# The attention loop of a gated cross-attention and MoE kernel, in another order on all five engines

### Which function is being tuned?

```python
# x: (8, 256, 256) float32, ctx_1024: (8, 256, 256) float32; 8 heads of 32
x = x + jnp.tanh(g_xattn[0]) * _L0_xattn_ref(_layernorm(x), ctx_1024, Wq, bq, Wk, bk, Wv, bv, Wo, bo)
x = x + jnp.tanh(g_ffn[0]) * _L0_ffn_ref(_layernorm(x), Wg, W1, b1, W2, b2, W3, b3)

# _L0_xattn_ref(x, y): causal attention, queries from x, keys and values from y
q = _heads(x @ Wq.T + bq); k = _heads(y @ Wk.T + bk); v = _heads(y @ Wv.T + bv)
attn = softmax(einsum('bhqd,bhkd->bhqk', q, k) / sqrt(32) + causal)
out = concat_heads(einsum('bhqk,bhkd->bhqd', attn, v)) @ Wo.T + bo

# _L0_ffn_ref(x): 8 experts of width 512, each token goes to its best 2
gout = xt @ Wg.T; topv, topi = top_k(gout, 2); w = softmax(topv)
h = silu(xt @ W1[e].T + b1[e]) * (xt @ W2[e].T + b2[e])
out = sum over the 2 experts of w * (h @ W3[e].T + b3[e])
```

### What was edited?

All five streams are put in another order; the operations themselves stay the same. The second statistics become a function of their own, and the DMA helper `stack` takes one part (high or low) and its slots instead of all three transfers of q or k.

```diff
 SyncE (issues the DMAs)
+            def stack(which, part, slots, b, q):
 ...
                 if has(b - 2):
-                    row_store(b - 2)
+                    results(b - 2)
 ...
                     sp.sem_inc(stood_alone, 1)
-                    stack(0, q_stack[1 - q], b + 1, 1 - q)
-                    stack(1, k_stack[1 - q], b + 1, 1 - q)
+                    stack(1, HI, (0, 1), b + 1, 1 - q)
+                if has(b):
+                    shift(b, 1, q)
+                if has(b + 1):
+                    stack(1, LO, (2,), b + 1, 1 - q)
+                    stack(0, HI, (0, 2), b + 1, 1 - q)
+                    stack(0, LO, (1,), b + 1, 1 - q)
+                if has(b - 2):
+                    row_store(b - 2)
 ScalarE
             def step(b, q, r):
-                if has(b):
-                    v_out(b, q)
                 if has(b + 1):
                     y_high(b + 1, 1 - q, r + q)
+                if has(b - 1):
+                    split_chunk(b - 1, 2)
+                if has(b):
+                    split_chunk(b, 0)
+                if final(b):
+                    x2_high(b - 2)
                 if has(b):
                     shift_out(b, 0)
-                    split_chunk(b, 0)
-                if has(b - 1):
-                    ctx_high(b - 1, 0)
-                if has(b - 2):
+                if final(b):
                     x2_turn_out(b - 2)
                 if has(b):
                     split_chunk(b, 1)
+                if has(b - 2) and not final(b):
+                    x2_high(b - 2)
+                if has(b + 1):
+                    qk_high(1, b + 1)
+                if has(b - 1):
+                    ctx_high(b - 1, 0)
+                if has(b):
                     shift_out(b, 1)
                 if has(b + 1):
                     qk_high(0, b + 1)
+                if has(b):
+                    expo(b, 0)
+                if final(b):
+                    gate_exp(0)
+                if has(b - 2) and not final(b):
+                    x2_turn_out(b - 2)
                 if has(b - 1) and not final(b):
                     ctx_high(b - 1, 1)
                 if has(b + 1):
-                    qk_high(1, b + 1)
-                if has(b):
-                    expo(b, 0)
-                    if final(b):
-                        gate_exp(0)
-                    expo(b, 1)
-                    split_chunk(b, 2)
+                    v_out(b + 1, 1 - q)
                 if has(b + 2):
                     x_high(b + 2)
-                if has(b - 1) and not final(b):
-                    x2_high(b - 1)
+                if has(b):
+                    expo(b, 1)
+                if final(b):
+                    split_chunk(b, 2)
 GpSimd: w_low(b-1, 2) and x2_low(b-2) at the head of the step, ahead of w_low(b, 1), in place of
 w_low(b, 2) and x2_low(b-1) at its end; rstd(b-2, second) ahead of both
 TensorE
                 if has(b):
                     shift_turn(b, 0)
                     pe.wait_ge(max_done, b * HG + 1)
                     scores(b, 1, q)
-                if has(b - 2) and has(b):
+                if has(b + 1):
+                    k_mul(b + 1)
+                if has(b + 1):
+                    q_mul(b + 1)
+                if final(b):
+                    r_mul(b - 2)
+                if has(b):
+                    shift_turn(b, 1)
+                    pe.wait_ge(max_done, b * HG + 2)
+                    pe.wait_ge(shift_in[0], (b + 1) * 16)
+                    scores_t(b, 0, q)
+                if has(b - 2) and not final(b):
                     r_turn(b - 2)
                 if has(b - 1):
                     mix(b - 1, 1, 1 - q)
 ...
                 if has(b + 1):
-                    q_mul(b + 1)
-                if has(b - 2) and not final(b - 1):
+                    v_mul(b + 1)
+                if has(b - 2) and not final(b):
                     r_mul(b - 2)
 ...
                     scores_t(b, 1, q)
-                if has(b + 1):
-                    v_mul(b + 1)
+                if has(b - 1) and not final(b):
+                    o_mul(b - 1)
 VectorE
             def step(b, q, r):
+                if final(b):
+                    norm(b - 2, xn2, mv2, rs2, rstd2, xn2_done, x2h_done)
 ...
                 if has(b + 1):
                     x_turn_out(b + 1)
+                if has(b - 2) and not final(b):
+                    norm(b - 2, xn2, mv2, rs2, rstd2, xn2_done, x2h_done)
                 if has(b):
                     maxima(b, 1)
+                if has(b + 1):
+                    qk_low(1, b + 1)
+                if has(b - 1) and not final(b):
+                    context_low(b - 1, 0)
 ...
-                if has(b - 1):
-                    denominators(b - 1, 1)
-                    context_low(b - 1, 0)
-                    context(b - 1, 1)
                 if has(b + 1):
                     qk_low(0, b + 1)
-                if has(b - 1):
-                    context_low(b - 1, 1)
-                if has(b - 2):
-                    logit_out(b - 2)
-                if has(b + 1):
-                    qk_low(1, b + 1)
                 if has(b + 2):
                     row_stats(b + 2, st1, ln1_a)
                 if has(b - 1):
-                    residual(b - 1)
+                    denominators(b - 1, 1)
+                    context(b - 1, 1)
                 if has(b + 2):
                     mean_var(b + 2, st1, mv1, ln1_a, ln1_b)
+                    var_eps(b + 2, mv1, ve1, ln1_b, var1)
+                if has(b - 2):
+                    logit_out(b - 2)
                 if has(b - 1):
-                    dve.wait_ge(x1_done, b)
-                    dve.sem_inc(stood_alone, 1)
-                    row_stats(b - 1, st2, ln2_a)
 ...
+                    context_low(b - 1, 1)
                 if has(b + 2):
                     norm(b + 2, xn, mv1, rs1, rstd1, xn_done, xh_done)
-                if has(b - 1) and not final(b):
-                    norm(b - 1, xn2, mv2, rs2, rstd2, xn2_done, x2h_done)
+                if has(b - 1):
+                    residual(b - 1)
+                    second_stats(b - 1)
```

More of the change, by code:

```diff
@@ L332, in load_chunk @@
                              wffn[bass.ds(c, 1)].rearrange("a p n -> (a p) n")).then_inc(w_in[buf], 16)
[L334 to L339, removed]
+            def stack(which, part, slots, b, q):
+                dst = (q_stack, k_stack)[which][q]
+                high_done, low_done = ((q_hi, q_st), (k_hi, k_st))[which]
+                sp.wait_ge(low_done if part == LO else high_done, b + 1)
+                for slot in slots:
+                    sp.dma_start(dst[HD * slot:HD * (slot + 1), :, :].rearrange("p (a m) t -> p a (m t)", m=HG),
                                  qk_st[which][part][:, :, :].rearrange("p m t -> p (m t)"),
                                  ).then_inc(stack_in[q], 16)
-            stack(0, q_stack[0], 0, 0)
-            stack(1, k_stack[0], 0, 0)
+            stack(0, HI, (0, 2), 0, 0)
+            stack(0, LO, (1,), 0, 0)
+            stack(1, HI, (0, 1), 0, 0)
+            stack(1, LO, (2,), 0, 0)
             sp.wait_ge(aw_lo, 4)
@@ L371, in step @@
                 if has(b - 2):
-                    row_store(b - 2)
-                if has(b - 1) and has(b):
+                    results(b - 2)
+                if has(b - 1):
                     sp.wait_ge(wlo_done, b * WC)
@@ L379, in step @@
                                  ).then_inc(y_in[q], 16)
-                if has(b):
-                    shift(b, 1, q)
-                if final(b):
-                    return
                 if has(b + 1):
+                    sp.wait_ge(wlo_done, b * WC + 1)
+                    load_chunk(b * WC + 3, 0)
                     if begun(b * HG):
@@ L387, in step @@
                     sp.sem_inc(stood_alone, 1)
-                    stack(0, q_stack[1 - q], b + 1, 1 - q)
-                    stack(1, k_stack[1 - q], b + 1, 1 - q)
-                    sp.wait_ge(wlo_done, b * WC + 1)
-                    load_chunk(b * WC + 3, 0)
+                    stack(1, HI, (0, 1), b + 1, 1 - q)
[8 more added lines that the diff above has]
+                if has(b + 1):
                     sp.wait_ge(wlo_done, b * WC + 2)
                     load_chunk(b * WC + 4, 1)
-                if has(b - 1):
-                    results(b - 1)
             steps(sp, step)
@@ L534, in _ @@
             x_high(1)
+            v_out(0, 0)
             def step(b, q, r):
-                if has(b):
-                    v_out(b, q)
                 if has(b + 1):
                     y_high(b + 1, 1 - q, r + q)
+                if has(b - 1):
[4 more added lines that the diff above has]
+                    x2_high(b - 2)
                 if has(b):
                     shift_out(b, 0)
-                    split_chunk(b, 0)
-                if has(b - 1):
-                    ctx_high(b - 1, 0)
-                if has(b - 2):
+                if final(b):
```

(30 more changed lines are left out.)

### What did one profiled run look like?

How to read it: one execution, slowest core, us unless ns; L and a number is a source line. 1 busy time by engine, 2 the same in 40 slices (tenths; PEclk the granted TensorE clock), 3 DMA queues, 4 the chain that set the end, 5 groups by cost and what they waited for, 6 DMA issues and landing times. The chain is left out here.

```text
span 385.2 us, 8837 instructions
## 1 busy us (share of the span) xinstructions
PE 308.5 (80%) x2870; PEld 216.9 (56%) x2892; DVE 276.0 (72%) x605; ACT 204.0 (53%) x334; POOL 206.1 (53%) x162
## 2 busy tenths in 40 slices
PE   0667779797887887616999999999999999999710
PEld 0445557575665675403566666666666666666510
DVE  3645789787989887896976989966666666666610
ACT  3346779777977878403355655444444444444310
POOL 6125749575957676105355556545555565555331
PEclk9958999989999999875999999999999999999985
DMA  7965555837474667872134324324433223233210
GB/s 254 271 188 106 187 158 174 218 113 219 140 189 151 188 151 222 282 272 56 57 84 83 58 37 63 59 43 59 61 63 58 48 44 57 47 55 48 30 14 0
DMA packets 29253, 44.35 MB, mean 115 GB/s; under 512 B 6592, under 2 KB 23104, under 8 KB 28832
## 3 DMA queue, kind: packets, MB, share of 16 engines
q1 hardware_dynamic: 21728, 34.38, 30.0%
q0 software_dynamic: 7488, 9.48, 15.3%
HBM read 29.06 MB, written 9.37 MB: 100 GB/s over the span
## 5 line engine op out<-in xcount | busy, mean ns | idle before, releaser
L781 PE MATMUL ps<-ffn_w_hi,xn 128*128 x312 | 100.3, 383 | 0.3 <-ACT xn L590 0.3
L736 POOL DMA_INDIRECT out<-y_out,scatter_rows x24 | 38.3, 1597 | 40.6 <-issue 19.8
L781 PE MATMUL ps<-ffn_w_lo,xn 128*128 x156 | 59.8, 384 | 0.0
L726 POOL DMA_INDIRECT region_x<-token_rows,gather_rows x39 | 40.3, 1034 | 35.1 <-DMA token_rows<-region_q 13.7
L781 PE MATMUL ps<-ffn_w_hi,region_w 128*128 x312 | 57.5, 273 | 2.0 <-DVE region_w L1536 1.5
L655 POOL TENSOR_TENSOR ffn_w_lo<-region_w,ffn_w_hi 128x1024 f32 (+1 forms) x22 | 47.3, 2156 | 10.1 <-ACT region_w L453 10.0
L1523 DVE SCALAR_TENSOR_TENSOR region_w<-ps,region_a 128x512 f32<-128x512 f32 x78 | 50.2, 686 | 0.3 <-issue 0.3
L781 PEld LDWEIGHTS ps<-ffn_w_hi,xn 128*128 128x128 f16 x312 | 30.9, 99 | 33.9 <-issue 2.2
L584 ACT ACTIVATE region_w<-ps 128x512 f16<-128x512 f32 x39 | 23.3, 596 | 48.1 <-PE ps L1024 48.1
L781 PE MATMUL ps<-ffn_w_lo,region_w 128*128 x156 | 42.5, 273 | 0.0
L1519 DVE COPY slot_gate<-region_x 128x1 f32 x39 | 6.0, 153 | 48.7 <-PE ps L781 48.3
(11 more groups left out here) (171 smaller groups left out, 705.9 us busy)
## 6 DMA issues: line engine op xcount, KB each, us to landing
region_w<-in_wffn SPq DMA_DIRECT2D x24, 512.0 KB, 4.3
region_a<-region_q SPq DMA_DIRECT2D x48, 128.0 KB, 3.4
region_a<-in_bffn SPq DMA_DIRECT2D x2, 1920.0 KB, 7.4
region_a<-in_y SPq DMA_DIRECT2D x8, 256.0 KB, 3.7
out<-region_x SPq DMA_DIRECT2D x8, 256.0 KB, 4.9
token_rows<-x2h SPq DMA_DIRECT2D x8, 256.0 KB
region_x<-in_x SPq DMA_DIRECT2D x1, 1792.0 KB, 10.3
region_a<-in_bffn SPq DMA_DIRECT2D x1, 1280.0 KB, 6.3
```

Source lines behind the costliest of these rows:

```text
L726: pool.indirect_dma_start(xg[q], None, table, bass.IndirectOffsetOnAxis(ap=idx_g[:, i:i + 1], axis=0),).then_inc(xg_in[q], 16)
L736: pool.indirect_dma_start(out_flat[0:known, :], bass.IndirectOffsetOnAxis(ap=idx_s[:, i:i + 1], axis=0), yo[place(i)], None, bounds_check= ...
L781: mm = pe.matmul(dst, left(a, k), right(c, k), start=(n == 0), stop=(n == 3 * kts - 1))
```

### How fast was the old version?

| | |
|---|---|
| median of 3 runs | 389.74 us (388.42 to 391.5) |
| the profiled execution: time / span | 387.13 us / 385.2 us |
| busy over the span: PE, DVE, ACT, POOL | 80%, 72%, 53%, 53% |
| 106.6 to 119.7 us, of 13.1 us: PE, DVE, ACT, POOL busy | 11.03, 11.34, 10.90, 9.10 us |
| TensorE waiting for the stacks at the first scores, 40 to 150 us | 9.2 us in 6 waits, longest 1.9 |
| TensorE waiting for `logit_out` ahead of the output product, 40 to 150 us | 5.9 us in 5 waits, longest 2.1 |
| first and last row maximum (L1140, 16 of them) | start at 24.0 and 151.3 us |

### What happened to the run time?

Run time went up by 3.3%.

The changed kernel took 403.22 us in the median (400.11 to 405.34, four executions) where the kernel before took 389.29 (388.42 to 391.5): 1.0328 times as long, 95% interval 1.0279 to 1.0376. The profiled executions stand 13.0 us apart in their spans, 385.2 and 398.2. First the page of the changed kernel: its span, and each engine's busy time.

What follows compares the result with a forecast made beforehand. The prediction took the step to be bound by the chain from the late second reciprocal through norm, x_high and exponential to the next scores: plus 5 us over five steps, about 3 in the last, sum 8, so 398 us, range 386 to 407.

Steps and rivals of the forecast that it cites:

- Slower, about 398 us, within 386 to 407: Whole kernel: 8 us longer, so 398 us; chance 0.65 of being slower by over 1%.
- The wait for the stacks goes: Attention loop: stacked q and k are sent earlier, so the 1.64 us DMA wait at the end of the scores goes.
- The exponential, held behind x_high and the norm, sets the step: Attention loop: next scores need exponential (b,1), behind x_high(b+2) and its norm, itself behind reciprocal 2; 17.9 to 18.9 us a step.
- context_low 0.38, or 1.16 beside GpSimd: VectorE ahead of reciprocal 2: one context_low, 0.38 us undisturbed by an estimate, 1.16 where it ran beside GpSimd.
- the sum: Reciprocal 2 to next scores: 1.75, 0.4, 0.5, 0.4, 0.77, 0.62, 1.45 and about 1 us of hand-overs.
- Five steps of plus 1 us: Attention loop, steps 1 to 5: mean about 1 us longer than 17.45, plus 5 us in all.
- The last step 3 us more: Last step: norm(5), split, turn and gate product no longer done a step earlier, routing waits; about 3 us more.
- Faster if VectorE fills its idle time: Attention loop: early norm, VectorE fills 1.5 us idle; 1.3 us less in six steps, 382 us; chance 0.17 faster by over 1%.

### Why was the prediction right, and where it was not?

The main cause, as the runs showed it: in the new order VectorE's own queue sets the step, and that queue is longer. The second reciprocal begins 11.06 us after the maximum of its step instead of 6.28, and behind it stand, one by one, context, its low part, the residual with its wait for the output product, and the second statistics. The next maximum stands behind them all. So VectorE, which had waited 5.7 us for scores at the first maxima of steps 2 to 7, waited 0.3, and whatever lengthened its queue lengthened the step. Two things did so by measurement. Operations were held by GpSimd: ten context_low took 12.1 us, and 4.9 when GpSimd worked in short operations. And the residual waited 8.7 us for the output product (2.0 before), 4.0 of it in step 3, where the product came late behind shift rows that queued after a weight load; with that load put back alone the wait was 5.2 us and the kernel took 1.0161 times the time before, not 1.0328.

With the short GpSimd operations, the load put back and the exponential ahead of x_high, but the order of the products left new, steps 2 to 5 took 73.35 us, against 79.17 in the changed kernel and 72.16 before, and the kernel fell from 1.0328 to 1.0131 times the time before. Of the 5.82 us that came back there, 3.83 are step 3's. Most of what is left lies behind the maximum of step 6, where no later step covers the late residual: it starts 15.5 us after that maximum, in the changed kernel and with these edits, and 12.3 before. That last share is read from the traces; a kernel with the residual alone put back was not run. Nor does a run show what the late reciprocal costs by itself: with the reciprocal and its context put back to about 7 us after the maximum, the output product still came late, the residual stayed 16.1 to 16.5 us behind the maximum in steps 2 to 5, and the kernel took 402.13 us.

Point by point:

- *Slower, about 398 us, within 386 to 407.* It was slower, 403.22 us; the size was short, 8 us forecast and 13.9 measured. That the direction came out is in part luck, for the chain that was to add most of it was not the one that set the step.
- *The wait for the stacks goes.* Right: TensorE waited 8.2 us for them in steps 2 to 6 before, and not once after.
- *The exponential, held behind x_high and the norm, sets the step.* This is the step that failed. The hold was there, 3.6 us in three steps, and the step of the undisturbed kind came out at 18.85 to 19.17 us, about the forecast 17.9 to 18.9. But with the exponential alone put ahead of x_high the kernel took 402.83 us, the scores started 0.08 us after the residual instead of 1.22, the next maximum 2.84 us after it instead of 2.86, and a step of 18.98 us stood where 18.86 had been. The agreement in length came from two chains that both hang on the late reciprocal and end within some tenths of a microsecond of each other (the scores began at 117.77 and could be read by an estimate from 118.9, with the 1.10 us from scores to maximum of the kernel before; VectorE was free at 119.18); only the ScalarE one had been named. When GpSimd's operations alone were made short, TensorE waited for the exponential at the first scores of all five steps 2 to 6, 5.0 us in all, and still no maximum waited for scores.
- *context_low 0.38, or 1.16 beside GpSimd.* It was 1.97 in its new place, because it starts 0.44 us into a GpSimd operation of 2.14 and ends 0.27 after it. The place in the order, not the operation, set its length. This is the mis-sized term of the step: the second reciprocal began 12.8 us after the scores (117.77 to 130.56), where 11.0 to 12.0 had been forecast, and the next scores 6.5 us behind it (137.02), where the sum had 6.9. The low part of k just ahead of it, which reads a PSUM bank and one SBUF tensor, ran while GpSimd was busy too and took 0.87 us for its two operations, as elsewhere (0.86).
- *Five steps of plus 1 us.* Steps 1 to 5 grew by 9.40 us. Step 3 alone grew by 3.42: the load of 512 KB was issued ahead of the shift rows, which landed 7.0 us after their issue, TensorE stood still for 2.9 us and then ran 4.5 us at a granted clock of 0.62. The prediction had not looked at SyncE's order at all. With that load put back step 3 took 19.18 us instead of 22.29. Step 1 grew by 2.39 us, from 16.95 to 19.34, and took 17.54 with the three edits.
- *The last step 3 us more.* From the maximum of step 6 to the logit it was 4.63 us more, 3.65 in step 6 and 0.98 behind the maximum of step 7. The direction was right; the named reason, the split and turn of the norm moved into the last step, was smaller than the late residual: 3.17 us of it are there before the norm starts.
- *Faster if VectorE fills its idle time.* VectorE did fill it, but with longer operations: 16.93 to 17.46 us busy in each of the steps 2 to 5, where it had been 15.46 to 16.87.

The Trainium skill, "SBUF — State Buffer", sections "Terms" and "Who interferes with whom", states that a VectorE instruction with two SBUF inputs contends with a GpSimd instruction that reads SBUF, and that the shared pair of ports is held for the full instruction while the loser is blocked. The traces agree: 1.97 us beside an operation of 2.14, 0.49 on average when these were cut in four, and no effect on the low part of k with its one tensor in SBUF (0.87 us beside GpSimd, 0.86 elsewhere).

The Trainium skill, "DMA: Bandwidth & Descriptors", section "Queues, rings and completion order", states that on each DMA engine the descriptors of a ring are taken in order. The traces agree: 2 KB took 7.0 us to be usable behind a weight chunk, the load of y, another chunk and two of the transfers to the stacks, and TensorE waited 0.7 us in all for such rows once one of the chunks was issued behind them.

### What carries over to other kernels?

When a reordering frees the engine that waited, ask which queue is then the fullest, and follow its whole line to the point where it meets the next iteration; two chains that end together can hide each other, so an edit that shortens one may show nothing, as the exponential's did here. Compare the steps one by one before a gain is put down to a cause: three different edits each gave back about 3 us of the same disturbed step. Look also at the queue that only issues transfers: a small one that the critical engine needs must not be issued behind large ones that nobody waits for yet. Work that a loop hides is paid for in full in its last iteration.

### What was not expected of the hardware?

Cutting an operation of GpSimd in four cost GpSimd 0.4 to 0.6 us a chunk (2.54 to 2.75 us for four pieces against 2.14 for one) and gave VectorE 7.2 us back over ten operations. And a pause of TensorE cost more than its length: after most of 3 us without work the granted clock was 0.62 over the next 4.5 us, and the output product went at 0.21 us a matmul instead of 0.11.
